# Block attention with the causal mask added on the way to SBUF, probabilities divided ahead of the transpose, and a projection in another order

### What is the reference?

```python
x = x + deformable_conv(group_norm(x))       # batch norm and gelu inside; untouched
t = _to_tokens(x)                            # (8, 1024, 384)
t = t + _L1_attn_ref(_ln_t(t), ...)          # block attention
t = t + _L1_ffn_ref(_ln_t(t), ...)           # head attention

def _L1_attn_ref(x, w_qkv, w_ln, w_proj):    # 64 blocks of 128 tokens, 12 heads of 32
    qkv = xb @ w_qkv
    q, k, v = jnp.split(qkv, 3, axis=-1)
    q, k = (rms(q), rms(k))
    ...                                      # heads; rotation of q and k by position
    att = jnp.einsum('bgnqd,bgnkd->bgnqk', q, k) * scale
    att = jnp.where(mask, att, -jnp.finfo(att.dtype).max)   # mask: lower triangle
    att = jax.nn.softmax(att, axis=-1)
    y = jnp.einsum('bgnqk,bgnkd->bgnqd', att, v)
    ...
    y = y @ w_proj

def _L1_ffn_ref(hidden_states, ...):         # 6 of 12 heads kept per image
    router_in = hidden_states.mean(axis=1)
    _, top_idx = jax.lax.top_k(router_in @ Wr + br, K)
    ...                                      # head_mask m from top_idx
    def proj(W, b):
        return (hidden_states @ W + b).reshape(B, S, H, D).transpose(0, 2, 1, 3)
    q = proj(Wq, bq) * m
    k = proj(Wk, bk) * m
    v = proj(Wv, bv) * m
    probs = jax.nn.softmax(scores, axis=-1)  # over 1024 tokens
    ctx = jnp.einsum('bhqk,bhkd->bhqd', probs, v)
    x = ctx @ Wo + bo + hidden_states        # then a layer norm
```

### Which lines change?

VectorE adds the mask to the scores while it takes them from PSUM to `prob` in SBUF, takes the maxima there, and ScalarE puts the exponentials in place of the scores. The probabilities are divided by their sums in SBUF before they are transposed; the mixing then has `v` as its weights and writes the mixed rows already turned, 32 partitions a head, into the bank of `h`, and the mixed rows are no longer transposed. Turns are put in a new order on every engine, with the projection of block i-1 inside the making of q, k and v of block i+2, and GpSimd takes the root of each block's variance in the loop. In head attention the two pieces of the q and k projection are cut by input chunk instead of by q and k. The diff, cut to its core:

```diff
...
+                def rotated_qk(n):
                     pool.wait_ge(ms_ready, n + 1)
                     nc.gpsimd.tensor_tensor(rqk[:], ms[:], neg_half[:, 0:2], ALU.pow).then_inc(rqk_ready, 1)
+                    if not known(n) or n:
+                        pool.wait_ge(qkt_psum, 2 * n)
                     for w in range(2):
                         pool.wait_ge(parts, 2 * n + w + 1)
 
                         nc.gpsimd.tensor_tensor(qk[:, w], part_a[:, w], part_b[:, w], ALU.add).then_inc(rotated, 1)
-                pool.wait_ge(token_var, 1)
-                nc.gpsimd.tensor_tensor(token_rstd[:], tvar[:], neg_half[:], ALU.pow).then_inc(token_done, 1)
+                def token_root(n):
+                    pool.wait_ge(token_var, n + 1)
+                    nc.gpsimd.tensor_tensor(token_rstd[:, bass.ds(n, 1)], tvar[:, bass.ds(n, 1)], neg_half[:, 0:1],
+                                            ALU.pow).then_inc(token_done, 1)
+                for n in range(LAG):
+                    rotated_qk(n)
+                with pool.Fori(LAG, BLOCKS) as n:
+                    token_root(n - LAG)
+                    rotated_qk(n)
+                for n in range(BLOCKS - LAG, BLOCKS):
+                    token_root(n)
 
...
                 def maxima(n):
                     dve.wait_ge(s_psum, n + 1)
                     by_bank = "p (c r) -> p c r"
-                    for half, pair in enumerate(((0, 1), (2, 3))):
+                    for half, pair in enumerate(PAIRS):
+                        both = slice(pair[0], pair[1] + 1)
+                        part = prob[:].rearrange("p (c r) k -> p c r k", r=4)
                         for r in pair:
-                            last = nc.vector.tensor_reduce(top[:, r::4],
+                            last = nc.vector.tensor_tensor(part[:, :, r],
                                                            b_s[r][:, 0:C].rearrange("p (c k) -> p c k", k=P),
-                                                           AX.X, ALU.max)
-                        last.then_inc(mchain, 1)
+                                                           causal[:].unsqueeze(1).to_broadcast([P, CH, P]), ALU.add)
+                        last.then_inc(masked, 1)
+                        dve.wait_ge(masked, 2 * n + half + 1)
+                        nc.vector.tensor_reduce(top[:].rearrange(by_bank, r=4)[:, :, both], part[:, :, both], AX.X,
+                                                ALU.max).then_inc(mchain, 1)
                         dve.wait_ge(mchain, 2 * n + half + 1)
-                        both = slice(pair[0], pair[1] + 1)
                         nc.vector.tensor_scalar(neg_top[:].rearrange(by_bank, r=4)[:, :, both],
                                                 top[:].rearrange(by_bank, r=4)[:, :, both], -SCALE, None,
                                                 ALU.mult).then_inc(top_ready, 1)
 
-                def inverse(n):
-                    dve.wait_ge(prob_ready, 2 * n + 2)
-                    if not isinstance(n, int) or n:
-                        dve.wait_ge(mixed_ready, n)
-                    nc.vector.reciprocal(inv[:], psum[:]).then_inc(inv_ready, 1)
-                def divide(n):
-                    dve.wait_ge(av_psum, n + 1)
-                    dve.wait_ge(inv_ready, n + 1)
-                    hd = "p (h d) -> p h d"
-                    nc.vector.tensor_tensor(mixed[:].rearrange(hd, d=HD), b_s[3][:, 0:C].rearrange(hd, d=HD),
-                                            inv[:].unsqueeze(2).to_broadcast([P, HEADS, HD]),
-                                            ALU.mult).then_inc(mixed_ready, 1)
+                def divide(n, half):
+                    both = slice(PAIRS[half][0], PAIRS[half][1] + 1)
+                    by_bank = "p (c r) -> p c r"
+                    mine = inv[:].rearrange(by_bank, r=4)[:, :, both]
+                    dve.wait_ge(prob_ready, 2 * n + half + 1)
+                    nc.vector.reciprocal(mine, psum[:].rearrange(by_bank, r=4)[:, :, both]).then_inc(inv_ready, 1)
+                    dve.wait_ge(inv_ready, 2 * n + half + 1)
+                    part = prob[:].rearrange("p (c r) k -> p c r k", r=4)[:, :, both]
+                    nc.vector.tensor_tensor(part, part, mine.unsqueeze(3).to_broadcast([P, CH, 2, P]),
+                                            ALU.mult).then_inc(normed, 1)
 
                 def add(n):
 
                     blk = bass.ds(n, 1)
                     dve.wait_ge(out_psum, n + 1)
                     tok = y[:, blk].rearrange("p n o q -> p (n o q)")
-                    nc.vector.tensor_tensor(tok, tok, b_v[:, 0:C], ALU.add).then_inc(bchain, 1)
+                    nc.vector.tensor_tensor(tok, tok, b_ht[:, 0:C], ALU.add).then_inc(bchain, 1)
                     dve.wait_ge(bchain, n + 1)
                     dve.sem_inc(out_done, 1)
 
...
-                    c.step(nc.vector.tensor_copy(token_stats[:, blk], tmv[:]))
-                def turn(i, u, project, later):
-                    if later == 2:
-                        low(i + 2)
-                    inverse(i)
-                    if project:
+                    nc.vector.tensor_copy(token_stats[:, blk], tmv[:])
+                    nc.vector.tensor_scalar(tvar[:, blk], tmv[:, 0, 1:2], 1e-5, None, ALU.add).then_inc(token_var, 1)
+                def turn(i, u):
+                    maxima(i)
+                    if exists(i + 3):
+                        norm(i + 3)
+                    if exists(i - 1):
                         add(i - 1)
-                    divide(i)
-                    if project:
+                    for half in range(2):
+                        divide(i, half)
+                    if exists(i + 2):
+                        mean_square(i + 2)
+                    if exists(i + 3):
+                        low(i + 3)
+                    if exists(i + 2):
+                        rotate(i + 2)
+                    if exists(i - 1):
                         statistics(i - 1)
-                    if later:
-                        maxima(i + 1)
-                    if later == 2 and (not isinstance(i, int) or i + 3 < BLOCKS):
-                        norm(i + 3)
-                    if later == 2:
-                        rotate(i + 2)
 
...
                 def copy_qk(n):
-                    act.wait_ge(qkt_psum, n + 1)
-                    three(q_t[:], b_ht)
-                    three(k_t[:], b_s[0]).then_inc(qkt_ready, 1)
+                    for w, (dst, src) in enumerate(((k_t, b_s[0]), (q_t, b_s[1]))):
+                        act.wait_ge(qkt_psum, 2 * n + w + 1)
+                        three(dst[:], src).then_inc(qkt_ready, 1)
 
                 def copy_mixed(n):
-                    act.wait_ge(mt_psum, n + 1)
-                    three(mixed_t[:], b_v).then_inc(mt_ready, 1)
+                    act.wait_ge(av_psum, n + 1)
+                    three(mixed_t[:], b_ht).then_inc(mt_ready, 1)
 
                 def exponentials(n):
                     for half, heads in enumerate(HALVES):
                         act.wait_ge(top_ready, 2 * n + half + 1)
                         for head in heads:
-                            c, r = divmod(head, 4)
-                            last = nc.scalar.activation(prob[:, head], b_s[r][:, c * P:(c + 1) * P], ACT.Exp,
+                            last = nc.scalar.activation(prob[:, head], prob[:, head], ACT.Exp,
                                                         bias=neg_top[:, head:head + 1], scale=SCALE,
                                                         accum_out=psum[:, head:head + 1])
...
                 def copy_v(n, u):
                     act.wait_ge(v_psum, n + 1)
+                    if not known(n) or n >= 2:
+                        act.wait_ge(av_psum, n - 1)
                     nc.scalar.activation(v[u][:], b_v[:, 0:C], ACT.Copy).then_inc(v_ready, 1)
 
-                def turn(i, u, project, later):
-                    if later == 2:
-                        copy_h(i + 2)
+                def turn(i, u):
+                    if exists(i - 1):
+                        copy_mixed(i - 1)
+                    exponentials(i)
+                    if exists(i + 2):
+                        squares(i + 2)
+                    if exists(i + 3):
+                        copy_h(i + 3)
                     copy_prob(i)
-                    if later:
+                    if exists(i + 1):
                         copy_qk(i + 1)
-                    copy_mixed(i)
-                    if later:
-                        exponentials(i + 1)
-                    if later == 2:
-                        squares(i + 2)
+                    if exists(i + 2):
                         copy_v(i + 2, u)
 
...
                 def turn_h(n):
                     pe.wait_ge(h_ready, n + 1)
 
-                    pe.wait_ge(qkt_ready, n + 1)
+                    if not known(n) or n:
+                        pe.wait_ge(ht_ready, n)
```

(171 more changed lines are left out.)

13 lines of the change are left out of this document (3 added, 10 removed).

### What did one profiled run look like?

The page is one execution under the profiler, slowest core; times in us unless marked ns, Lnnn a source line. Parts: engine busy times, 40 slices in busy tenths (PEclk is TensorE's granted clock), DMA queues, the critical chain, the costliest instruction groups (busy, mean ns, idle before and its releaser), DMA issues. The chain is left out here.

```text
span 4141.4 us, 65000 instructions
## 1 busy us (share of the span) xinstructions
PE 3621.5 (87%) x18190; PEld 2114.5 (51%) x18190; DVE 2639.4 (64%) x4975; ACT 2239.2 (54%) x5328; POOL 1394.0 (34%) x1435
## 2 busy tenths in 40 slices
PE   7789999999999993599999999937898889988995
PEld 4344444444444442488778787713344434434442
DVE  4478888888888886454545555415566566666663
ACT  3344444444444443255555555515777776767772
POOL 2144444444444434311111111120043442433536
PEclk9999999999999996699999999958999999999996
DMA  9999998899989973100000000021222322222121
GB/s 359 345 381 332 353 337 326 332 346 345 336 332 343 341 291 100 56 12 13 13 13 11 13 13 13 14 79 36 77 63 57 86 63 57 72 81 59 50 63 39
DMA packets 230565, 647.34 MB, mean 156 GB/s; under 512 B 31142, under 2 KB 127942, under 8 KB 229958
## 3 DMA queue, kind: packets, MB, share of 16 engines
q0 software_dynamic: 82944, 453.02, 29.2%
q1 hardware_dynamic: 147398, 191.91, 15.0%
HBM read 520.21 MB, written 79.18 MB: 145 GB/s over the span
## 5 line engine op out<-in xcount | busy, mean ns | idle before, releaser
L668 PE MATMUL b_acc<-b_sampled,b_w 128*128 128x512 f32 x2592 | 1209.9, 594 | 0.0
L603 DVE SCALAR_TENSOR_TENSOR b_mix<-b_got,b_weight,b_mix 128x384 f32<-128x384 f32 x1728 | 1060.6, 620 | 231.7 <-ACT b_mix L626 140.2
L559 POOL DMA_INDIRECT b_got<-corner_table,b_index x576 | 586.0, 1017 | 775.2 <-DVE b_mix L603 621.4
L1829 DVE TENSOR_REDUCE e_neg_top<-e_next 128x1 f32<-128x1024 f32 x384 | 469.7, 1224 | 323.0 <-PE e_next L2097 293.8
L668 PEld LDWEIGHTS b_acc<-b_sampled,b_w 128*128 128x128 f32 x2592 | 449.2, 191 | 346.8 <-issue 346.8
L635 ACT ACTIVATE b_sampled<-b_tps 128x384 f32<-128x384 f32 x576 | 282.2, 490 | 565.7 <-PE b_tps L686 565.7
L1975 ACT ACTIVATE e_prob<-e_s 128x512 f32<-128x512 f32 x768 | 416.6, 597 | 200.1 <-PE e_s L2109 197.2
L1960 ACT ACTIVATE e_unused<-e_next,e_neg_top 128x1024 bf16<-128x1024 f32 x384 | 428.8, 1117 | 117.9 <-DVE e_neg_top L1829 107.2
L626 ACT ACTIVATE b_mix<-b_got,b_weight 128x384 f32<-128x384 f32 x576 | 354.4, 615 | 160.6 <-ACT b_sampled L635 105.1
L686 PEld LDWEIGHTS b_tps<-ident,b_mix 128*128 128x128 f32 x1728 | 222.8, 141 | 370.9 <-issue 327.3
L1100 ACT ACTIVATE d_prob<-d_back,d_neg_top 128x128 f32<-128x128 f32 x768 | 268.9, 389 | 176.6 <-DVE d_neg_top L1002 176.6
(11 more groups left out here) (199 smaller groups left out, 5100.9 us busy)
## 6 DMA issues: line engine op xcount, KB each, us to landing
corner_table<-y SPq DMA_DIRECT2D x32, 1536.0 KB, 15.1
e_stack<-e_high SPq DMA_DIRECT2D x384, 64.0 KB, 2.0
a_x<-in_x SPq DMA_DIRECT2D x8, 1536.0 KB, 10.5
c_x<-in_x SPq DMA_DIRECT2D x16, 768.0 KB, 4.4
tokens<-y SPq DMA_DIRECT2D x64, 192.0 KB, 1.9
e_tok<-tokens SPq DMA_DIRECT2D x8, 1536.0 KB, 7.0
e_stack<-e_low SPq DMA_DIRECT2D x192, 64.0 KB, 2.0
e_w_t<-tokens SPq DMA_DIRECT2D x8, 1536.0 KB, 7.3
```

The costliest lines, as they stand in the source:

```text
L559: nc.gpsimd.indirect_dma_start(out=got[t % SLOTS][:], out_offset=None, in_=table[:, :], in_offset=bass.IndirectOffsetOnAxis(ap=index[g][:, ...
L603: ins = nc.vector.scalar_tensor_tensor(dst[:], src[:, q * C:(q + 1) * C], weight[g][:, q, k, i:i + 1], dst[:], ALU.mult, ALU.add)
L668: last = nc.tensor.matmul(acc[g][co][:], w_conv[:, k, ci, co * P:(co + 1) * P], sampled[s % 2][:, ci], start=(k == 0 and ci == 0), stop=(k ...
L1829: nc.vector.reduce_max(neg_top[s % 2][:, t:t + 1], b_next[t % 2][:], AX.X, negate=True).then_inc(top_ready, 1)
```

### What were the times without the change?

| | |
|---|---|
| median of 3 runs | 4144.46 us (4140.5 to 4157.84) |
| the profiled execution's own time | 4143.26 us |
| its span | 4141.4 us |
| PE busy | 3621.5 us (87%) |
| PE weight load busy | 2114.5 us (51%) |
| DVE busy | 2639.4 us (64%) |
| ACT busy | 2239.2 us (54%) |
| POOL busy | 1394.0 us (34%) |

### Faster or slower?

Faster: a run takes 4.7% less time than it did.

The changed kernel takes 3956.73 us (3941.34 to 3957.44, 4 runs) against 4146.13 us, a ratio of 0.9531 with a 95% interval of 0.9504 to 0.9557. The profiled execution has a span of 3954.5 us, 186.9 us less than before.

The account below looks back on a forecast made before the run. PE was taken to bound block attention and the head stage before the change. From 4144 us, 132 for the blocks, 10 for the final root and 85 for the head stage came off, giving 3917 us, between 3845 and 3995.

Parts of the forecast that it names:

- the block term: Block attention: a block goes from 15.26 to 13.2 us, which over 64 blocks saves 132 us.
- the handover to the head stage: End of block attention: the final root, one GpSimd instruction put at 10 us, is spread over the blocks, saving 10 us.
- the head term: Head stage: the new projection order saves 110 us of matmuls over 48 heads, counted as 85 us for waits on ScalarE.
- The step that PE falls from about 15.0 to 12.2 us a block: Block attention: PE loses 0.82 us of mask matmuls, 0.55 of transposes and 1.5 of mixing a block.
- scores, mask, exponentials, division, transpose and copy back to the next scores: Block attention: this closed loop was said to add up to 12 to 13 us a block.
- the forecast's 13.2 us for this path: Block attention: block length taken from the 12 to 13 us loop plus a VectorE wait inside its turn.
- The step that had VectorE wait for the low part of `h`: Block attention: VectorE waits inside its turn for that part, one reason for taking 13.2 us a block.
- ScalarE "stays near 8.7 us": Block attention: ScalarE's work a block was expected to stay near 8.7 us after the change.
- The step on the matmuls: Head stage: 24 projection matmuls take 3.2 instead of 5.5 us, 2.3 us for each of 48 heads, 110 us.
- The step that some of a head's steps would wait for ScalarE: Head stage: ScalarE needs about 20 of a head's 27.5 us, so 85 of 110 us saved were counted.
- The forecast's 27.5 us for a head: Head stage: length of one head before the change, of which ScalarE was said to need about 20 us.
- The strongest case for slower: Block attention: VectorE's in-order queue makes 17 us a block, 112 us lost, head stage gains nothing: 4250 us; slower given 0.03.

### Why was the prediction right, and where it was not?

The forecast was 3917 us between 3845 and 3995, and 3956.7 us was measured. The direction and the range held. The forecast took 227 us off and the traces show 187. Of the three terms, the block term was too small (132 us counted, 148 measured), the handover to the head stage, where the single root stood, fit (10 counted, 8 measured), and the head term was twice what came (85 counted, 41 measured in the profile of the changed kernel). Another 10 us were lost up to the first block's copy of its mixed rows, 6 of them in stages that the change leaves alone.

**What made the kernel faster.** The main cause is in block attention, 148 of the 187 us. With order of the turns and division changed alone, mask and old mixing on PE, a block went from 15.27 to 14.21 us; with the new mixing as well, to 11.60 us (3853.1 us for the launch). In both PE was busy over 99% of the time. So the kernel before was bound by PE with gaps of about 1 us a block; the new order (with the division ahead of the transpose, which was not run apart from it) closed the gaps, and the mixing with `v` as weights took 2.6 us off a block, the larger part. Then the mask on VectorE, and with it the exponentials from SBUF, cost 1.32 us a block again: with the mask alone put back on PE the kernel was 104 us faster than as changed, 84 of them in the blocks. With the old mixing in place the same move of the mask was a small gain in the traces, 14.21 to 13.87 us a block, as PE was busy over 98% of the time there (the launches, 4018.4 and 4011.8 us, differ by less than their spread). The change is faster in spite of the part that its description leads with.

**PE's part of the sum.** The step that PE falls from about 15.0 to 12.2 us a block was mis-sized at both ends. Before the change PE is busy 439.17 of 470 us, 14.3 us in a block of 15.26, and not 15.0; after it PE is busy 715.23 of 805 us, 11.5 us a block. The new mixing takes 0.86 us and not the 1.2 that was estimated. The mask's 0.82 us did not come off PE's busy time: with the mask put back PE is busy 700.93 of 705 us, 11.5 us a block as well. No run shows why. The Trainium skill, "TensorE: Matmul & The Clock Gate", Part 3, says that matmuls of 32 columns whose outputs lie in different 32-partition strips overlap, 2.38 times as fast for three strips. The trace agrees in kind: in the head stage the same 1,152 instructions take 230 ns each in two strips by turns and 127 ns in four (265.7 and 146.8 us), 1.8 times.

**The loop that sets the block.** The forecast named scores, mask, exponentials, division, transpose and copy back to the next scores as the loop. Its first part holds and its second failed. The loop that binds runs beside PE: mask and maximum (2.24 us), 12 exponentials (4.65), the division of the second half of the heads (1.23), mean and root (1.08), rotation (2.35), token statistics (1.26), and the next mask, 12.81 us in one block of the trace. From the division on it does not go by transpose, copy and scores, which are done 1.20 us before the mask that takes them, but along VectorE's own queue, where mean, rotation and statistics stand ahead of the next mask. That the forecast's 13.2 us for this path came out near 12.92 was in this part luck. The step that had VectorE wait for the low part of `h` failed as well, as that part runs in the shadow of GpSimd's root. Nor did the division count for its length: with it left out, 1.9 us of VectorE work, a block became only 0.23 us shorter. The division of the first half is not on the loop, and beside that of the second half run the squares of q and k on ScalarE, which end 0.21 us before the mean starts; without the division VectorE waits for them in 62 of 64 blocks, 0.74 us each.

**ScalarE "stays near 8.7 us".** It went from 531.76 us in 935 to 572.18 in 805, 8.7 to 9.2 us a block. The forecast took exponentials from SBUF to cost what they do from PSUM. Twelve of them start 0.387 us apart from SBUF and 0.344 us apart from PSUM, 0.52 us a block, and all of it lies in the loop. The Trainium skill, "VectorE: DVE Perf Modes", section "The TRN2 errata", gives ScalarE 224 cycles and its elements from SBUF and 172 from PSUM at 1.2 GHz. By that page the difference is 52 cycles or 43 ns, an estimate; the trace agrees with 0.387 - 0.344 = 0.043 us.

**The head stage.** The step on the matmuls was right (110 us less expected, 118 measured). The step that some of a head's steps would wait for ScalarE, which was to take 25 us of it, was mostly wrong: with the exponentials behind the sums cut to half their columns the kernel before kept its time (ratio 0.999), and the new order then gave 55 us, where it gave 48 with full exponentials. PE's waits for these exponentials then stayed at 8 us with the new order, where they had grown from 10.9 to 19.4. So ScalarE took under 10 us of the saving. (The forecast's 27.5 us for a head is 26.8 in the trace, 1284.0 us for 48 heads; that changes nothing in the sum.) With the new order alone in the kernel before, where the stage became 55 us shorter in the trace, what took the rest of the gain were the other matmuls, 36 us longer in sum at a granted clock of 0.91 instead of 0.94, and 28 us more of waiting on PE, among it the waits for the DMA of the next head's stack (14.4 to 26.8 us) and for the exponentials ahead of its score tiles (10.9 to 19.4 us). That the waits lower the clock fits the traces, in which PE runs at half clock after its longest waits, but no run held the clock and changed the rest, so how the 64 us divide between cause and effect stays open. The term that failed is thus what PE loses again to slower matmuls and to longer waits for DMA, which the forecast put at nothing. The stage with the new order took 1226 to 1256 us in six traces of kernels that differ only in other stages, so against the one trace before, 1284 us, the saving is known only as 28 to 58 us.

The strongest case for slower, VectorE's queue at 17 us a block, didn't come: the block took 12.92 us. But its direction was real: VectorE's queue is part of the loop that took back 1.32 us a block of a possible 3.67 (15.27 - 11.60).

### What carries over to other kernels?

Before pricing a change by busy time, write down each engine's queue for one turn and follow the waits until they close; an operation off that closed path costs no time until it comes onto it, and taking one off the path gains only as much as the next path beside it allows. For the same 1.9 us of VectorE work the mask's move was worth 1.32 us a block, until PE bound, and the division 0.23 us, since the squares ran beside it and ended only 0.21 us earlier. When work leaves an engine that is nearly always busy, ask which loop is next, and don't put the removed work there: four mask matmuls of 0.82 us on PE became 1.5 us of the other loop. Nor does a part of a change have one price: the same move gained 0.34 us a block while the old mixing kept PE busy. And a saving in matmuls need not arrive whole in a stage in which PE also waits: here 55 of 119 us did in one pair of traces, so look at waits and granted clock before counting it.

### What did the runs show of the hardware?

In the head stage PE had less to do after the change, and its matmuls ran slower: the granted clock over the stage is 0.91 instead of 0.94. PE's longest wait for the exponentials behind the sums grew from 3.1 to 5.5 us, and what follows it runs at half clock (1.2 instead of 2.4 GHz), as here in the timeline of PE in the changed kernel:

```profile
3153.31 1.22 PE L2126 MATMUL e_next<-e_stack 96*128 96x512 f32 x2 [5.53 <-ACT e_unused L1988]
3154.33 1.05 PE L2138 MATMUL e_s<-e_stack 98*128 98x512 f32 x2
3155.32 1.94 PE L2152 MATMUL e_acc<-e_prob,e_v 128*32 128x512 f32 x8
...
3172.88 0.86 PE L2083 MATMUL e_z<-ident,e_h 128*128 128x128 f32 x3 [1.37 <-DVEq L1833]
...
3174.39 1.05 PE L2138 MATMUL e_s<-e_stack 98*128 98x512 f32 x2
...
3181.25 0.63 PE L2138 MATMUL e_s<-e_stack 98*128 98x512 f32 x2
```

and in its windows, PE alone (stretch, length, busy time, granted clock, DMA share, GB/s):

```profile
3153.30:3158.30 5.00, 4.99 (x15) 0.50 0.20 46
...
3181.00:3186.00 5.00, 5.00 (x24) 1.00 0.29 66
```

Two score matmuls take 1.05 us behind a wait of 5.53 us, where the granted clock is 0.50, and 0.63 us where it is 1.00; the mixing takes 1.94 us instead of 1.06. Long waits are not the only places: the score matmuls take 1.05 us again at 3174.39, behind waits of 0.7 to 1.4 us. In block attention the granted clock stayed at 1.00 with PE busy 89% of the time, with waits of 0.65 us on average for the divided probabilities:

```profile
PE d_back L1227 <- DVE d_prob L1042: 79.3, 123, 4.8
```

The order of column strips matters, not only their number: two strips in turn and then the other two took 230 ns an instruction, four in turn 127 ns, for the same products.
